# Moving weight splitting and squares off VectorE, and a new order of the jobs of a head pair, in an eight-core attention and MoE kernel

## The chip, the cores and the metric

The kernel runs on all 8 cores of one Trainium2 chip as one program. A time is the device time in microseconds of the slowest core. Engines are named as in the profile: PE is TensorE, ACT is ScalarE, DVE is VectorE, POOL is GpSimd, SP is SyncE.

## What is computed

Two transformer layers with adaptive layer norms. The change touches layer 0 alone, in its attention, over 4 sequences of 1024 tokens with 128 channels and 16 heads of 64:

```python
h = _layernorm(x, axis=-1) * (1 + ca) + sa
x = x + ga * _L0_attn_ref(h, ...)
# _L0_attn_ref:
qkv = jnp.einsum('bsd,dthe->bsthe', x, w_qkv) + b_qkv
scores = jnp.einsum('bqhe,bkhe->bhqk', q, k) / jnp.sqrt(jnp.float32(head_dim))
scores = scores - 1000000000.0 * (1.0 - causal)
weights = jax.nn.softmax(scores, axis=-1)
answers = jnp.einsum('bhqk,bkhe->bqhe', weights, v)
out = jnp.einsum('bqhe,hed->bqd', answers, w_out) + b_out
```

Behind it come a layer norm, a mixture of 8 experts with weights `w1`, `w2` (hidden width 512), and layer 1, which are as they were. The variances of the tokens for that layer norm, and the split of the expert weights into a high and a low fp16 half, are computed beside attention 0.

## The kernel before

`attention0` handles 4 batches times 8 pairs of heads, that is 32 pairs, in slots. Slot i attends pair i (12 score units), closes pair i-1 (its last two values units, the sums of its probabilities, the output projection) and prepares pair i+1 (q, k, v, the row maxima, and the shift, which turns the negative maxima). Slot -1 only prepares, slot 32 only closes.

Within a slot the work goes by a list written out by hand, `ORDER` (line 731). TensorE, ScalarE and VectorE each walk it in this order and take the part that is theirs, so a job that waits holds everything that stands behind it on its engine. The list's entries:

- `("q",)`, `("k",)`: projections of the next pair, in fp16, three products each. ScalarE writes the high half (L1107), VectorE the low one (L1238), and with the low half the bank is free.
- `("v",)`: eight 128-wide blocks (L1005 to L1007), copied by ScalarE (L1118).
- `("max", k, c)`: raw scores of row tile k against key chunk c for the maxima (L1014), 12 a slot, reduced by VectorE, masked on the diagonal (L1250) or plain (L1253). Behind the last one VectorE takes the maximum of both halves (L1257) and its negative (L1261), `minus_max`.
- `("shift",)`: turns `minus_max` (L1021); ScalarE copies it (L1123).
- `("score", u)`: unit u of the scores, keys by queries, in 64x128 tiles, one for each head of the pair (L959 to L975). ScalarE takes the exponential (L1095). Units 0 and 1 land in the buffer `total`, the others in a ring of four buffers `probs`. GpSimd adds them to `total` in order of u (L1204), but starts only when the values of units 0 and 1 have been multiplied.
- `("values", u)`: probabilities times values in fp32, in 128x64 tiles (L985). Units 10 and 11 are done in the following slot, as `("earlier", 10)` and `("earlier", 11)`. Behind the latter ScalarE copies the result out (`o_raw`, L1102).
- `("sum",)`: column sums of `total` (L1052), which needs all of GpSimd's adds. VectorE turns them, takes eight reciprocals (L1274), turns them back (L1278) and scales `o_raw` to `normed` (L1284).
- `("out",)`: output projection of `normed` in fp32 (L1058), added into `xT` by VectorE (L1332).

All results but those of values go to three PSUM banks in strict rotation: a job waits for the reader of the third job ahead of it. A score's bank is freed by its exponential, the others by the last reader of the bank.

`background(i)` adds jobs behind `("v",)` in some slots: `h` (four transposes, making the modulated tokens of the next batch; slots 2, 3, 10, 11, 18, 19), `gate` (slot 1), `raw` (raw router logits; slots 13, 21, 29) and `tokens` (slots 9, 12, 17, 20, 25, 28): four transposes of finished tokens, whose means and sums of squares are taken by VectorE on its own (from line 1310).

In slots 0 to 15 one of 16 parts of the expert weights is split: ScalarE scales it into the high half behind `W_AFTER_ACT` (L1130), VectorE makes the low half behind `W_AFTER_DVE` (L1342), and SyncE then loads the next part into the raw buffer. GpSimd also scales tokens (L1153; slots 4, 12, 20) and adds a bias to `xT` (L1181; slots 6, 14, 22) between its adds, behind the adds of units 3, 5, 7 and 9. In slot 32, 20 matmuls stand behind the sums that only keep TensorE busy (L1075).

Of the kernel before, what the change touches and what calls it, by code (L numbers as in the profile page):

```python
# [14 lines left out]
P = 128  # L15
BATCH = 4
SEQ = 1024
CH = 128
TOK = BATCH * SEQ
CHUNK = 512  # L20
# [6 lines left out]
OWN_TILES = SEQ // P  # L27
# [20 lines left out]
WS = 16.0  # L48
# [674 lines left out]
def unit(u):  # L723
# [8 lines left out]
    ("k",), ("q",), ("score", 0), ("earlier", 10), ("sum",), ("earlier", 11), ("score", 1), ("score", 2), ("score", 3), ("score", 4),  # L732
    ("values", 0), ("values", 1), ("max", 7, 0), ("max", 3, 0), ("out",), ("score", 5), ("max", 5, 0), ("values", 2), ("max", 1, 0),
    ("max", 4, 1), ("values", 3), ("score", 6), ("max", 6, 1), ("values", 4), ("score", 7), ("max", 5, 1), ("score", 8),
    ("max", 2, 0), ("values", 5), ("score", 9), ("max", 4, 0), ("max", 7, 1), ("v",), ("max", 0, 0), ("values", 6), ("max", 6, 0),
    ("score", 10), ("values", 7), ("values", 8), ("values", 9), ("score", 11), ("shift",),
# [20 lines left out]
W_AFTER_ACT, W_AFTER_DVE = ("score", 1), ("max", 5, 0)  # L757
# [81 lines left out]
def attention0(nc, chip):  # L839

    SCALE = 1.0 / (float(np.sqrt(DH0)) * WS * WS)
    with ExitStack() as ctx:
# [39 lines left out]
        max_ready = sem("max_ready")  # L882
        minus_ready = sem("minus_ready")
# [196 lines left out]
        def _(act):  # L1080
            def slot(i, order, turn):
                nxt, n_par = i + 1, (i + 1) % 2
                for x in order:
# [25 lines left out]
                    elif x[0] == "h":  # L1109
# [4 lines left out]
                                             scale=chip.mod[:, 0, CA, batch:batch + 1], bias=chip.mod[:, 0, SA, batch:batch + 1]).then_inc(h_high_ready, 1)  # L1114
                    elif x[0] == "v":
# [11 lines left out]
                    if x == W_AFTER_ACT and 0 <= i < W_PARTS:  # L1127

                        act.wait_ge(w_loaded[i % 2], 16 * (i // 2 + 1))
                        nc.scalar.mul(w_part(0, i), w_raw[i % 2][:], WS).then_inc(w_high_ready, 1)  # L1130

# [13 lines left out]
        def _(pool):  # L1145
# [37 lines left out]
            def slot(i, order, turn):  # L1183
# [10 lines left out]
                for u in range(2, NU):  # L1194
# [9 lines left out]
                    nc.gpsimd.tensor_tensor(acc, acc, probs_of(i, u), ALU.add).then_inc(added, 1)  # L1204
                    if u % 2 and u < 10:
# [18 lines left out]
        def _(dve):  # L1224
            link = Link(dve, dve_chain)

            def run_job(x, turn, i):
# [77 lines left out]
                elif x[0] == "tokens":  # L1305
# [5 lines left out]
                    link(nc.vector.tensor_scalar(mean4[:], mean4[:], 1.0 / CH, None, ALU.mult))  # L1311
                    nc.vector.tensor_tensor(centred4[:], turned_x, mean4[:].unsqueeze(2).broadcast_to([P, CHUNK // P, CH]), ALU.subtract)\
                        .then_inc(free, 1)

                    dve.wait_ge(free, turn.frees)
                    link(nc.vector.tensor_tensor(centred4[:], centred4[:], centred4[:], ALU.mult))
# [928 lines left out]
```

## Time and profile before

| | us |
|---|---|
| median of 3 runs | 1437.14 (1432.91 to 1556.38) |
| the profiled execution | 1431.97, with a span of 1430.2 on its slowest core |
| spans of the eight cores | 1423.5 to 1430.2 |

| engine | busy us | share of the span |
|---|---|---|
| PE | 1267.6 | 89% |
| DVE | 1004.3 | 70% |
| POOL | 786.2 | 55% |
| ACT | 714.2 | 50% |

The busy time of PE counts each matmul until its result has left the array, so matmuls that follow each other overlap, and short gaps between them do not show as idle time. Attention 0 runs from about 49 to 1062 us of the span. A slot is counted here from the first shift matmul (L1021) of the one to that of the next; slot 1 starts at 99.01 us, slot 31 at 1018.99.

### The profile page before, as it was taken

What the parts mean: (1) busy time and instruction counts of PE and PEld (TensorE: products, weight loads), DVE (VectorE), ACT (ScalarE), POOL (GpSimd) and SP (SyncE); (2) the same over time, 40 slices, a digit from 0 to 9 for tenths busy, and PEclk for the clock granted to TensorE, in tenths of its full rate; (3) what the DMA queues carried; (4) which work ended last, traced back from release to release, by engine and by line L of the source; (5) the groups of instructions that cost most, each with busy time, mean ns of one, the idle gap of its engine ahead of it and who ended that gap; (6) DMA issues with size and microseconds to landing.
All of it is one profiled execution on the core that took longest, in us unless ns stands there. A gap on an engine that the chain in (4) does not pass through costs nothing. (4 is left out here: it accounts for less than half of the span.)

```text
span 1430.2 us, 25369 instructions; the slowest of 8 cores (1423.5 to 1430.2 us)
## 1 busy us (share of the span) xinstructions
PE 1267.6 (89%) x9706; PEld 525.0 (37%) x9706; DVE 1004.3 (70%) x2242; ACT 714.2 (50%) x964; POOL 786.2 (55%) x557
## 2 busy tenths in 40 slices
PE   2499999999999999999999999999978994699788
PEld 2233333433333344443444433434333431122233
DVE  3757777777877777677776777777526996777245
ACT  2155444454544444554444544455417862277576
POOL 0445657654455656546666466654626861855256
PEclk9899999999999999999999999999978997699979
DMA  7000000000000000000000000000000002111000
GB/s 217 24 9 9 8 9 16 9 8 9 8 8 9 8 9 1 1 2 1 1 1 2 2 1 1 2 1 1 2 1 1 1 1 83 50 33 35 1 1 8
DMA packets 11371, 21.20 MB, mean 15 GB/s; under 512 B 1116, under 2 KB 5468, under 8 KB 10996
## 3 DMA queue, kind: packets, MB, share of 16 engines
q1 hardware_dynamic: 7092, 17.49, 3.9%
q10 hardware_dynamic: 4160, 2.10, 0.6%
q8 instruction: 78, 1.28, 0.4%
q14 instruction: 41, 0.34, 0.1%
HBM read 19.32 MB, written 0.26 MB: 14 GB/s over the span
## 5 line engine op out<-in xcount | busy, mean ns | idle before, releaser
L1204 POOL TENSOR_TENSOR total<-total,probs 128x1024 f32<-128x1024 f32 (+2 forms) x320 | 550.7, 1721 | 418.5 <-PE o L985 317.4
L1095 ACT ACTIVATE probs<-pair_banks 128x1024 f32<-128x1024 f32 (+2 forms) x320 | 239.3, 768 | 395.0 <-PE pair_banks L975 385.3
L1250 DVE CUSTOM_DVE_ANT_0 masked<-pair_banks,consts_sb 128x256 bf16<-128x256 f32 (+3 forms) x512 | 225.9, 485 | 52.0 <-PE pair_banks L1014 50.0
L985 PE MATMUL o<-probs,values 128*64 128x512 f32 (+3 forms) x1280 | 252.1, 490 | 0.0
L1253 DVE TENSOR_REDUCE maxima<-pair_banks 128x2 f32<-128x1024 f32 x128 | 156.6, 1223 | 53.3 <-PE pair_banks L1014 53.2
L1014 PE MATMUL pair_banks<-k_high,q_high 64*128 64x512 f16 (+3 forms) x768 | 114.3, 335 | 30.4 <-DVE maxima L1250 26.1
L1591 POOL TENSOR_TENSOR hidden_low<-active,hidden_high 128x512 f16<-128x512 f32 x100 | 116.3, 1168 | 38.1 <-ACT hidden_high L1569 30.9
L959 PE MATMUL pair_banks<-q_high,k_high 64*128 64x512 f16 (+3 forms) x768 | 129.0, 333 | 6.3 <-DVE h L1292 2.3
L975 PE MATMUL pair_banks<-shift,shift_rows 64*128 64x512 f16 (+3 forms) x768 | 126.7, 326 | 0.3 <-ACTq L1126 0.3
L963 PE MATMUL pair_banks<-q_low,k_high 64*128 64x512 f16 (+3 forms) x768 | 126.8, 327 | 0.0
L961 PE MATMUL pair_banks<-q_high,k_low 64*128 64x512 f16 (+3 forms) x768 | 126.8, 327 | 0.0
L1238 DVE SCALAR_TENSOR_TENSOR k_low<-pair_banks,bqk,k_high 128x1024 f16<-128x1024 f32 x32 | 41.1, 1284 | 111.0 <-ACT k_high L1107 111.0
L985 PEld LDWEIGHTS o<-probs,values 128*64 128x64 f32 x1280 | 69.5, 136 | 89.3 <-issue 47.6
L2088 DVE TENSOR_REDUCE quad_maxima<-wide 128x1 f32<-128x1024 f32 x64 | 75.8, 1220 | 25.1 <-PE wide L1897 25.1
L959 PEld LDWEIGHTS pair_banks<-q_high,k_high 64*128 64x128 f16 x768 | 37.4, 94 | 148.6 <-issue 66.8
L1577 ACT ACTIVATE active<-hidden,cols 128x512 f32<-128x512 f32 x100 | 68.8, 689 | 25.4 <-PE hidden L1503 19.9
L1014 PEld LDWEIGHTS pair_banks<-k_high,q_high 64*128 64x128 f16 x768 | 32.5, 95 | 132.3 <-DVE maxima L1250 51.6
L1967 ACT ACTIVATE probs<-scores 128x512 f32<-128x512 f32 x128 | 69.0, 601 | 21.8 <-PE scores L1942 21.4
L1058 PE MATMUL pair_banks<-normed,w_out 128*128 128x512 f32 x128 | 64.7, 628 | 2.6 <-DVE normed L1284 2.6
L1095 ACT ACTIVATE total<-pair_banks 128x1024 f32<-128x1024 f32 x64 | 65.4, 1024 | 0.6 <-PE pair_banks L975 0.6
L1274 DVE RECIPROCAL compact<-sums_turned 32x16 f32<-32x16 f32 x256 | 62.7, 245 | 4.1
L1118 ACT COPY values<-pair_banks 128x1024 f32<-128x1024 f32 x32 | 32.4, 1012 | 61.4 <-PE pair_banks L1007 61.4
(316 smaller groups left out, 2504.2 us busy)
## 6 DMA issues: line engine op xcount, KB each, us to landing
w_raw<-in_w SPq DMA_DIRECT2D x16, 256.0 KB, 2.7
mlp_raw<-in_up SPq DMA_DIRECT2D x9, 256.0 KB, 2.7
mlp_raw<-in_down SPq DMA_DIRECT2D x9, 256.0 KB, 2.7
xT<-in_xT SPq DMA_DIRECT2D x1, 2048.0 KB, 19.5
tokens<-in_L_attn_x ACTq DMA_DIRECT2D x3, 512.0 KB, 27.3
w_qkv_raw<-in_w_qkv SPq DMA_DIRECT2D x3, 512.0 KB, 15.5
rope_sb<-in_rope SPq DMA_DIRECT2D x1, 1536.0 KB, 6.4
wmod<-in_wmod SPq DMA_DIRECT2D x1, 768.0 KB, 10.3
```

The costliest lines, as they stand in the source:

```text
L959: pe.matmul(out[:, s, 0:n], k_high[par][rows, keys], q_high[par][rows, here], start=True, stop=False)
L961: pe.matmul(out[:, s, 0:n], k_low[par][rows, keys], q_high[par][rows, here], start=False, stop=False)
L963: pe.matmul(out[:, s, 0:n], k_high[par][rows, keys], q_low[par][rows, here], start=False, stop=False)
L975: pe.matmul(out[:, s, 0:n], chip.shift_rows[rows, :], shift[par][rows, here], start=False, stop=True).then_inc(score_ready, 1)
L985: pe.matmul(o_psum[DH0 * s:DH0 * (s + 1), c, q0 - c * CHUNK:q0 - c * CHUNK + n], v[i % 2][:, j, s, :], probs_of(i, u)[:, s, :], start=(j = ...
L1014: first, ins = (pe.matmul(out[:, s, 0:n], q_high[par][rows, k * P:(k + 1) * P], k_high[par][rows, c * CHUNK:c * CHUNK + n], start=True, st ...
L1095: nc.scalar.activation(probs_of(i, u), src[:, :, 0:unit(u)[3]], ACT.Exp, scale=SCALE).then_inc(probs_ready, 1)
L1204: nc.gpsimd.tensor_tensor(acc, acc, probs_of(i, u), ALU.add).then_inc(added, 1)
L1250: nc.vector.tensor_tensor_reduce(masked[turn.bank][:, s, 0:n], src[:, s, 0:n], const(chip, "mask_strip")[:, CHUNK - n:], 1.0, LOWEST, ALU. ...
L1253: nc.vector.tensor_reduce(maxima[:, :, c, k:k + 1].rearrange("p s k -> p (s k)"), src[:], AX_X, ALU.max).then_inc(free, 1)
L1591: nc.gpsimd.tensor_tensor(low[t % RING][:], active[t % RING][:], high[t % RING][:], ALU.subtract).then_inc(low_ready, 1)
L2088: nc.vector.tensor_reduce(maxima[:, j, k:k + 1], wide[job.bank][:], AX_X, ALU.max).then_inc(wide_free[job.bank], 1)
```

## The change

The order of the jobs is rewritten. The weights' low half is made by GpSimd behind its add of unit 8, from a raw part that ScalarE has scaled in place; ScalarE's two multiplies stand behind values 2. Of a `tokens` job VectorE keeps the means (now negated), and ScalarE takes the squares, with the mean as its bias and the sums as accumulator output.

```diff
 ORDER = [
-    ("k",), ("q",), ("score", 0), ("earlier", 10), ("sum",), ("earlier", 11), ("score", 1), ("score", 2), ("score", 3), ("score", 4),
-    ("values", 0), ("values", 1), ("max", 7, 0), ("max", 3, 0), ("out",), ("score", 5), ("max", 5, 0), ("values", 2), ("max", 1, 0),
-    ("max", 4, 1), ("values", 3), ("score", 6), ("max", 6, 1), ("values", 4), ("score", 7), ("max", 5, 1), ("score", 8),
-    ("max", 2, 0), ("values", 5), ("score", 9), ("max", 4, 0), ("max", 7, 1), ("v",), ("max", 0, 0), ("values", 6), ("max", 6, 0),
-    ("score", 10), ("values", 7), ("values", 8), ("values", 9), ("score", 11), ("shift",),
+    ("q",), ("k",), ("earlier", 10), ("earlier", 11), ("sum",), ("score", 0), ("score", 1), ("score", 2), ("score", 3), ("score", 4),
+    ("max", 2, 0), ("values", 0), ("values", 1), ("max", 5, 1), ("score", 5), ("max", 4, 0), ("values", 2), ("max", 7, 1),
+    ("score", 6), ("max", 3, 0), ("values", 3), ("score", 7), ("max", 6, 0), ("values", 4), ("max", 7, 0), ("score", 8),
+    ("max", 6, 1), ("values", 5), ("score", 9), ("max", 5, 0), ("values", 6), ("values", 7), ("max", 0, 0), ("score", 10),
+    ("max", 1, 0), ("values", 8), ("values", 9), ("max", 4, 1), ("score", 11), ("v",), ("shift",), ("out",),
 ]
...
-W_AFTER_ACT, W_AFTER_DVE = ("score", 1), ("max", 5, 0)
+W_AFTER_ACT = ("values", 2)
+W_UNIT_POOL = 8
...
+                    elif x[0] == "tokens":
+                        _, batch, c = x
+
+                        act.wait_ge(mean4_ready, 2 * batch + c + 1)
+                        for k in range(CHUNK // P):
+                            at = batch * OWN_TILES + c * (CHUNK // P) + k
+                            ins = nc.scalar.activation(centred4[:, k, :], src[:, 0, k * P:(k + 1) * P], ACT.Square, bias=mean4[:, k:k + 1],
+                                                       accum_out=chip.token_squares[:, at:at + 1])
+                        ins.then_inc(bank_free[turn[x].bank], 1)
...
                         nc.scalar.mul(w_part(0, i), w_raw[i % 2][:], WS).then_inc(w_high_ready, 1)
+
+                        act.wait_ge(w_high_ready, 2 * i + 1)
+                        nc.scalar.mul(w_raw[i % 2][:], w_raw[i % 2][:], WS).then_inc(w_high_ready, 1)
...
                     nc.gpsimd.tensor_tensor(acc, acc, probs_of(i, u), ALU.add).then_inc(added, 1)
+                    if u == W_UNIT_POOL and i < W_PARTS:
+
+                        pool.wait_ge(w_high_ready, 2 * (i + 1))
+                        nc.gpsimd.tensor_tensor(w_part(1, i), w_raw[i % 2][:], w_part(0, i), ALU.subtract).then_inc(w_low_ready, 1)
...
                     link(nc.vector.tensor_reduce(mean4[:], turned_x, AX_X, ALU.add))
-                    link(nc.vector.tensor_scalar(mean4[:], mean4[:], 1.0 / CH, None, ALU.mult))
-                    nc.vector.tensor_tensor(centred4[:], turned_x, mean4[:].unsqueeze(2).broadcast_to([P, CHUNK // P, CH]), ALU.subtract)\
-                        .then_inc(free, 1)
-
-                    dve.wait_ge(free, turn.frees)
-                    link(nc.vector.tensor_tensor(centred4[:], centred4[:], centred4[:], ALU.mult))
-                    at = batch * OWN_TILES + c * (CHUNK // P)
-                    link(nc.vector.tensor_reduce(chip.token_squares[:, at:at + CHUNK // P], centred4[:], AX_X, ALU.add))
+                    nc.vector.tensor_scalar(mean4[:], mean4[:], -1.0 / CH, None, ALU.mult).then_inc(mean4_ready, 1)
...
-                    if x == W_AFTER_DVE and 0 <= i < W_PARTS:
-
-                        dve.wait_ge(w_high_ready, i + 1)
-                        nc.vector.scalar_tensor_tensor(w_part(1, i), w_raw[i % 2][:], WS, w_part(0, i), ALU.mult, ALU.subtract)\
-                            .then_inc(w_low_ready, 1)
```

## Rows read from the trace of the kernel before

**Rows 1.** Spans and granted clock of the cores, the slowest.
```profile
core 4: 1430.2 us, clock 0.952
```

**Rows 2.** Busy time by stretches: length, engines, granted clock, DMA share, GB/s.
```profile
99.01:573.89 474.88, 445.32 (x3884) 187.51 (x3883) 360.10 (x811) 227.85 (x274) 273.43 (x171) 0.97 0.03 8
573.89:1018.99 445.10, 434.39 (x3898) 185.81 (x3897) 333.40 (x804) 220.34 (x257) 259.36 (x156) 1.00 0.01 1
285.24:317.30 32.06, 30.06 (x259) 12.52 (x257) 23.86 (x53) 14.99 (x18) 18.79 (x13) 0.95 0.03 9
513.72:542.32 28.60, 28.44 (x258) 11.97 (x256) 21.89 (x53) 14.99 (x18) 17.18 (x12) 1.00 0.01 1
602.54:633.62 31.08, 29.20 (x261) 12.37 (x262) 24.23 (x57) 15.18 (x18) 17.11 (x11) 1.00 0.00 1
633.62:663.47 29.85, 29.07 (x261) 12.35 (x261) 21.73 (x53) 14.74 (x17) 16.94 (x10) 1.00 0.01 2
724.42:754.70 30.28, 30.12 (x273) 13.80 (x273) 21.43 (x53) 14.06 (x16) 16.95 (x10) 1.00 0.01 2
871.71:900.35 28.64, 28.45 (x257) 12.00 (x258) 21.45 (x52) 14.06 (x16) 16.96 (x10) 1.00 0.01 1
```

**Rows 3.** Line L1342: duration in ns (min/median/max), first and last start.
```profile
L1342 DVE SCALAR_TENSOR_TENSOR w12T<-w_raw,w12T x16: 825/2798/2812, 86.4 to 560.1; 128x512 f16<-128x512 f32 x16
```

**Rows 4.** Timeline, slot 7: start, length, engine, line, [idle before, releaser].
```profile
305.58 0.34 PE L1014 MATMUL pair_banks<-k_high,q_high 64*128 64x384 f16 x2 [1.84 <-DVE maxima L1250]
```

**Rows 5.** Timeline of TensorE in slot 26, from scores over values to the output.
```profile
881.18 0.38 PE L975 MATMUL pair_banks<-shift,shift_rows 64*128 64x512 f16 x2
881.49 1.94 PE L985 MATMUL o<-total,values 128*64 128x512 f32 x8
...
883.89 1.98 PE L1058 MATMUL pair_banks<-normed,w_out 128*128 128x512 f32 x4
885.81 0.34 PE L959 MATMUL pair_banks<-q_high,k_high 64*128 64x384 f16 x2
```

**Rows 6.** Forms in slot 26 (busy, mean ns, idle before), then line L1204 overall.
```profile
L1204 POOL TENSOR_TENSOR total<-total,probs 128x1024 f32<-128x1024 f32 x4 | 9.4, 2354 | 10.9 <-PE o L985 10.6
...
L1204 POOL TENSOR_TENSOR total<-total,probs 128x768 f32<-128x768 f32 x2 | 3.6, 1815 | 0.2
...
L1095 ACT ACTIVATE probs<-pair_banks 128x256 f32<-128x256 f32 x2 | 0.8, 383 | 1.6 <-POOL total L1204 0.9 <-PE pair_banks L975 0.7
...
L1204 POOL TENSOR_TENSOR total<-total,probs x320: 717/1812/2809, 82.7 to 1045.1; 128x1024 f32<-128x1024 f32 x96, 128x768 f32<-128x768 f32 x32, 128x256 f32<-128x256 f32 x32
```

**Rows 7.** Timeline of ScalarE and VectorE, slot 26: the two halves of k.
```profile
873.65 1.11 ACT L1107 ACTIVATE k_high<-pair_banks,bqk 128x1024 f16<-128x1024 f32 x1 [0.28 <-PE pair_banks L939]
...
874.80 1.28 DVE L1238 SCALAR_TENSOR_TENSOR k_low<-pair_banks,bqk,k_high 128x1024 f16<-128x1024 f32 x1 [3.23 <-ACT k_high L1107]
```

**Rows 8.** Five lines by themselves: durations in ns (min/median/max), first and last start.
```profile
L1130 ACT ACTIVATE w12T<-w_raw x16: 622/622/632, 79.4 to 551.5; 128x512 f16<-128x512 f32 x16
...
L1591 POOL TENSOR_TENSOR hidden_low<-active,hidden_high x100: 1143/1156/1610, 1084.7 to 1421.7; 128x512 f16<-128x512 f32 x100
...
L1153 POOL TENSOR_TENSOR tokens<-tokens,token_inverse x12: 607/612/615, 48.6 to 478.3; 128x256 f32<-128x256 f32 x12
...
L1257 DVE TENSOR_TENSOR maxima<-maxima x32: 166/402/722, 68.6 to 1017.9; 128x8 f32<-128x8 f32 x32
...
L1261 DVE TENSOR_SCALAR minus_max<-maxima x32: 202/203/757, 68.8 to 1018.6; 128x16 f16<-128x16 f32 x32
```

**Rows 9.** Timeline of the end of attention 0 (slot 32).
```profile
1046.55 1.94 PE L1052 MATMUL pair_banks<-total,sum_ones 128*32 128x512 f32 x8 [4.91 <-POOL total L1204]
...
1054.15 0.65 PE L985 MATMUL o<-probs,values 128*64 128x256 f32 x4
...
1055.99 1.23 DVE L1284 TENSOR_TENSOR normed<-o_raw,inverse 128x1024 f32<-128x1024 f32 x1 [3.37 <-ACT o_raw L1102]
1057.36 3.19 PE L1058 MATMUL pair_banks<-normed,w_out 128*128 128x512 f32 x4 [2.56 <-DVE normed L1284]
```

More of the change, by code:

```diff
@@ L882, in attention0 @@
         max_ready = sem("max_ready")
+        mean4_ready = sem("mean4_ready")
         minus_ready = sem("minus_ready")
```

## The prediction

> **What bounds the kernel now.** I read the spans first: the profiled execution spans 1430.2 us and was timed at 1432.0; the runs' median is 1437.1, so sums against the trace can come out some 5 us under what is measured [rows 1]. Then the busy time by stretches, cut at the start of each shift projection: slots 1 to 15 take 474.9 us and slots 16 to 30 445.1, with TensorE busy 96% of both together [rows 2]. So attention 0 is the place, and TensorE its bound, except where it waits. A clean slot (16, 22 to 24, 26, 27, 30; also 6 and 14 of those with expert weights) takes 28.6 us with 0.2 us of true idle time. Slots that cost more, in the same view: 32.06 where an expert-weight part is split (slot 7), 31.08 with a token turn (17), 29.85 with an h turn (18), 30.28 with raw logits (21). Against 15 x 28.64 = 429.6 the second half carries 15.5 us: four token turns of 2.44, two h turns of 1.21 and two raw ones of 1.64. The first half carries 45.3, of which two token turns, four h turns and a raw one explain 11.4: 34 us are left, and only this half has expert weights.
>
> The 34 us are one pattern. The low half of a weight part, L1342, takes 825 ns at best and 2798 as a median of 16 [rows 3]: it begins while a GpSimd add runs and ends half a us after that add does. TensorE then stands 1.84 us in front of a maximum because VectorE has not freed its bank [rows 4], and in seven of these slots a stretch at half clock follows (0.95 granted over slot 7, 1.00 from slot 14 on) [rows 2].
>
> What the busy share hides is the change of tile shape. From the last 64x128 matmul of a score to the first 128x64 one of values 0.31 us pass, against 0.216 inside scores; and the output projection takes 1.92 us until the next score starts, where four passes of 0.43 are 1.72: 0.1 for its first pass, 0.1 to leave it [rows 5]. I take 0.1 for leaving the values too.
>
> **The change, part by part.**
> 1. Expert weights off VectorE. L1342 goes (16 x 2.8 us). ScalarE gets a second 512-wide multiply, 0.62 us like the first [rows 8], and does both after exp 5, where it waits for score 6: by the walk below exp 5 ends 1.6 us before exp 6 can start, and the pair takes 1.3. Behind the second multiply, which waits for the first, stand exp 6 and so the maximum that takes its bank; without the gap it would cost 1.3 x 16 = 21 us at worst. GpSimd gets a subtraction of the form of L1591, 1.16 us [rows 8], behind the add of unit 8; adds 9 to 11, and the sums that wait for them, come 1.2 us later. The sums then still have 0.7 us. The next load of the raw buffer, which SyncE starts after the subtraction, has over 30 us. Sum: -34 us, with the half-clock stretches in it; least -20.
> The row says 1156 ns here against 825 on VectorE alone. The Trainium skill (GPSIMD Engine Reference, 4.1 Engine selection) advises against this move: two-input elementwise work is about 2x slower there. By that factor, an estimate of 1.65 us, sums would have 0.2 us left and the total stays.
> 2. Squares off VectorE. A token turn costs 2.44 us a slot, of which an h turn's 1.21 (same four transposes and an eviction) bounds the TensorE part. The rest is VectorE: mean, scale, subtract (which frees the bank), square, reduce. After it, the bank waits for reduce and scale, then four 128-wide squares on ScalarE; no row has that form, the nearest is a 256-wide exp at 383 ns [rows 6], so about 1.5 us with a bias column, 2.3 if reading the accumulator costs 0.2 each. Behind the squares on ScalarE stand the shift's copy and q_high; the q projection waits for the squares' bank and then for that copy. Gain between 0 and 1.23 a slot; I take 0.6, 6 x 0.6 = 4 us. After attention 0 squares follow the exps of this stage with no table load between, so none is added.
> 3. The row. Old order: 24 shape changes in a slot; new order (v, shift, output, q, k, the last two values, sums, five scores, then maxima, scores and values in turn): 18. Removed are the separate score 0, the second values group around sums, the excursions to output and to v, and one values group. Six times 0.10 to 0.15 us, less 0.1 for a first fp32 pass that stays: 0.69 us a slot.
> 4. What waits in the new order. I walked a slot, t = 0 at the start of v, with stream times of [rows 5], evictions and reductions of [rows 6, 7], 0.2 to 0.3 us from the end of streaming to the reader's start and 0.06 from a reader's end to TensorE. v ends 1.35, shift 1.8, output 3.6, q 4.9, k 6.2 (its three banks are free at 2.7, 3.8 and 5.2, in time). k_high starts 0.2 behind k, k_low 0.03 behind that [rows 7]: k_low ends 9.0, score 1 may start 9.1, TensorE is there at 9.06. Scores end 12.65, V0 and V1 14.7. VectorE, after sums (transposes, eight reciprocals, normed: 5.3 us from 9.15), is free at 14.5 and starts its 12 us of maxima then; they end 27.6. GpSimd starts at 15.0: adds 2 to 6 are four of 2354 ns and one of 1815 with 0.08 between [rows 6], ending 26.5. Exp 10 needs add 6 (ring of four), score 11 needs exp 10's bank: 26.6 + 0.4 + 0.06 = 27.04, when TensorE is there at 26.94. Next v at 27.7.
> So TensorE's own length is 27.55, GpSimd's loop 27.66, and VectorE has about 1 us. Old own length by the same count: 28.15, so the old order lost 0.48 to small waits. I allow the new one 0.35: 27.9 a slot, a gain of 0.74, times 30 = 22 us. Ends: 0 (waits eat it) and 0.97, 29 us.
> 5. GpSimd's extras. In slots 4, 12, 20 it also scales tokens, four times 0.61 us (L1153 [rows 8]), in 6, 14, 22 it adds a bias, four shorter ones. Two of the four lie ahead of add 6, and the loop has no slack: +1.3 and +1.0, 3 x 2.3 = +7 us. In the old order the walk leaves over 2 us there, and slots 6 and 14 show no stall.
> 6. Ends. In the opening slot v stands behind the last maximum instead of beside VectorE's maxima: +1.5 us, given back in part in slot 0. In the tail the sums run at 1046.55, then 20 warming matmuls, then the last values at 1054.15, and only then o_raw; normed waits 3.4 us for it, the output starts 1057.36 [rows 9]. The new order has both values groups ahead of sums: normed follows the inverse, output starts about 3.2 us earlier, less 0.7 for a later V1. Together -2 us (-4 to +2).
>
> Sum: -34 - 4 - 22 + 7 - 2 = -55, rounded -56: 1432.0 - 56 = 1376 us.
>
> **The rivals.**
> A. As summed: 1366 (no small waits) to 1390 (only 20 from the weights). Chance 0.55.
> B. A small VectorE operation misses its gap. The max of halves (L1257) lasts 166 to 722 ns, and minus_max (L1261) once 757 instead of 203 [rows 8]: each waits out a running add. In the walk L1257 begins at 27.6, just before add 7 ends at 27.86; 0.25 us later it would meet add 8, 1.8 us long [rows 6], minus_max would come at 30.0, and shift start 1.0 us late. Over 30 slots +30: 1406; in half of them 1391. For it: a margin under 0.3. Against: shift has v (1.35 us) ahead of it. The Trainium skill (GPSIMD Engine Reference, 1. Specifications) names the cause, an SBUF interface shared with VectorE operations with two SBUF inputs or in a two-port mode; the trace agrees (2798 against 825 ns). Chance 0.22.
> C. The row does not do what it is there for: its evictions (ScalarE has v, shift, q, k in turn; k_low's end meets score 1 within 0.1 us) stop TensorE for the 0.7 it saves, and GpSimd's extras still cost 7. Then -34 - 4 + 7 - 2 = -33: 1399 to 1420. Chance 0.13.
> D. Slower: GpSimd becomes the bound. The loop V1, adds 2 to 6, exp 10, score 11, v has no slack. If the adds stretch (the longest took 2809 ns [rows 6]), TensorE stops once a slot before score 11, and behind such stops of 1.8 us the old trace mostly shows a half-clock stretch (slot 7 at 0.95 of 32 us [rows 2]: 3.4 us of it, 1.7 lost). 1.9 us of waiting a slot cancels the 56; at 2.0 + 1.7 it is +111 - 56 + 1432 = 1487. For it: the missing slack. Against: the adds last 2354 ns whatever VectorE does in clean slots. Chance 0.06.
> E. Better than A's end: 0.04.
>
> **The numbers.** Likeliest is A, 1376, its own range 1366 to 1390. The range that leaves out no more than 2 in 10 takes in B: 1362 to 1408. A change of 2% is 28.7 us, about what can be told from none: faster needs less than 1408.4. A, B nearly whole, E and a fifth of C give 0.82; the rest of C and a little of B, 0.12; D 0.06.
>
> **What would show it.** Clean slots, start of v to start of v, of 27.7 to 28.1 us (step 4), and weight slots like clean ones (step 1) with no half-clock stretch. Slots 4, 6, 12, 14, 20, 22 longer by about 1 us, with exp 10 waiting for GpSimd (step 5). Token slots at 29.5 to 30.5. In the tail normed right behind the inverse. Clean slots of 28.6 or more would make me wrong; TensorE waiting for minus_max means B, for q_low, k_low or the shift's copy C, for exp 10 with more than 1 us D.

## The result and the profile after

| | before | after |
|---|---|---|
| median of 4 runs, us | 1437.33 | 1368.79 (1362.56 to 1527.36) |
| ratio, 95% interval | | 0.950 [0.947, 0.953] |
| the profiled execution, us | 1431.97 | 1365.65 |
| its span on the slowest core | 1430.2 | 1363.8 |

The change takes 5.0% off the time. The forecast was 1376. Each median is of all four executions, of which one before (1556.38) and two after (1371.93, 1527.36) had cores of one die at a lower granted clock and took longer; the ratio is of the others, 1365.65 and 1362.56 among them. The page of the changed kernel, its parts 1 and 2 (busy time of each engine; granted clock of TensorE in 40 slices):

```profile
span 1363.8 us, 25410 instructions; the slowest of 8 cores (1348.1 to 1363.8 us)
...
PE 1243.5 (91%) x9706; PEld 527.1 (39%) x9706; DVE 965.1 (71%) x2208; ACT 729.6 (53%) x1028; POOL 798.9 (59%) x573
...
PEclk9899999999999999999999999999968876799989
```

VectorE has 39 us less work, GpSimd 13 and ScalarE 15 more, and TensorE's busy time fell by 24 though it does the same multiplications, since changes of tile shape and time at half clock are counted as busy. Cut as in [rows 2], core 3 of the profile after, with slots 1 to 15, slots 16 to 30, and then single slots: 7 (a weight part), 14 and 4 (weight part and GpSimd's extras), 17 (tokens), 11 (h), 21 (raw), 27 (clean):

```profile
94.05:519.69 425.64, 419.36 (x3882) 183.96 (x3880) 325.64 (x789) 239.02 (x305) 284.15 (x186) 1.00 0.03 10
519.69:945.53 425.84, 422.16 (x3900) 185.77 (x3898) 330.73 (x792) 223.95 (x289) 260.76 (x158) 1.00 0.01 2
263.05:290.68 27.63, 27.63 (x260) 12.00 (x258) 21.06 (x52) 15.56 (x19) 18.90 (x13) 1.00 0.04 11
463.75:492.06 28.31, 27.68 (x258) 11.99 (x258) 22.23 (x53) 14.65 (x18) 17.32 (x14) 1.00 0.04 10
178.18:207.13 28.95, 27.97 (x259) 12.07 (x256) 23.08 (x53) 15.99 (x20) 19.98 (x16) 1.00 0.04 10
547.29:575.36 28.07, 28.07 (x263) 12.42 (x261) 21.08 (x52) 14.65 (x18) 17.55 (x11) 1.00 0.01 2
375.27:403.75 28.48, 28.27 (x263) 12.45 (x261) 21.87 (x53) 16.23 (x21) 19.24 (x13) 1.00 0.03 10
660.97:690.84 29.87, 29.66 (x274) 13.71 (x272) 23.63 (x54) 16.68 (x26) 18.18 (x13) 1.00 0.01 2
832.36:859.96 27.60, 27.60 (x256) 12.00 (x257) 21.07 (x52) 13.77 (x17) 16.16 (x10) 1.00 0.00 1
```

Both halves now cost the same, 425.6 and 425.8 where 474.9 and 445.1 were, and a slot with a weight part costs what a clean one does, 27.63 against 27.60. The granted clock is 1.00, its upper level of 2.4 GHz, over both halves. Of the 66.4 us between the two spans, 68.5 went in slots 1 to 30 (919.98 to 851.48), 5.0 ahead of slot 1 (99.01 to 94.05) and 2.4 from slot 31 to the layer norm. The part behind attention 0, whose code is the same, took 9.5 back: on cores 2 and 3 it lasts 377.3 and 377.5 us, against 364.9 to 369.5 on the others. The spans and the granted clock of three cores after:

```profile
core 2: 1362.3 us, clock 0.948
core 3: 1363.8 us, clock 0.947
...
core 5: 1348.1 us, clock 0.964
```

The stretch by stretch view of cores 3 and 5 (the same window of both, the first line core 3) shows it as clock:

```profile
1000.00:1100.00 100.00, 96.02 (x375) 40.35 (x375) 73.99 (x265) 71.05 (x120) 67.19 (x58) 0.79 0.00 1
```
```profile
1000.00:1100.00 100.00, 96.45 (x428) 40.09 (x426) 86.13 (x267) 76.03 (x128) 74.45 (x64) 0.97 0.00 1
```

With the engine equally busy, core 3 gets through 375 matmuls and core 5 through 428: there the records of core 3 hold half clock (1.2 GHz) for 112.6 us on end.

What the row (the order of TensorE's jobs in a slot) now waits for shows in the timeline of ScalarE in slot 27 (exps of units 10 and 11), and in the waits of ScalarE over slots 1 to 30 (us in all, times, longest):

```profile
857.54 0.38 ACT L1097 ACTIVATE probs<-pair_banks 128x256 f32<-128x256 f32 x1 [2.05 <-POOL total L1218]
...
858.90 0.60 ACT L1097 ACTIVATE probs<-pair_banks 128x512 f32<-128x512 f32 x1 [0.97 <-POOL total L1218]
```
```profile
ACT probs L1097 <- POOL total L1218: 128.7, 95, 2.5
```

The late exps of the slot stand behind GpSimd's adds, through the ring of four probability buffers. TensorE hardly feels it in a clean slot, but there is no slack left.

### The profile page after: what moved, and what is told of

It reads as the page before. It is cut to its first block and busy times, and to the rows that moved or that the text cites. A ratio compares the mean times of both kernels' runs of the same rounds, so it can differ in the third digit from the quotient of the medians.

```text
span 1363.8 us, 25410 instructions; the slowest of 8 cores (1348.1 to 1363.8 us)
## 1 busy us (share of the span) xinstructions
PE 1243.5 (91%) x9706; PEld 527.1 (39%) x9706; DVE 965.1 (71%) x2208; ACT 729.6 (53%) x1028; POOL 798.9 (59%) x573
## 5 line engine op out<-in xcount | busy, mean ns | idle before, releaser
L1268 DVE CUSTOM_DVE_ANT_0 masked<-pair_banks,consts_sb 128x384 bf16<-128x384 f32 (+3 forms) x512 | 222.8, 486 | 31.9 <-PE pair_banks L1016 28.4
L987 PE MATMUL o<-probs,values 128*64 128x512 f32 (+3 forms) x1280 | 242.4, 482 | 0.4 <-ACT probs L1097 0.4
L1016 PE MATMUL pair_banks<-k_high,q_high 64*128 64x512 f16 (+3 forms) x768 | 128.2, 331 | 7.3 <-DVE maxima L1268 2.7
L1343 DVE SCALAR_TENSOR_TENSOR xT<-pair_banks,mod,xT 128x1024 f32<-128x1024 f32 x32 | 41.1, 1284 | 83.9 <-PE pair_banks L1060 83.9
L1016 PEld LDWEIGHTS pair_banks<-k_high,q_high 64*128 64x128 f16 x768 | 37.1, 93 | 112.3 <-issue 44.0
L1097 ACT ACTIVATE total<-pair_banks 128x1024 f32<-128x1024 f32 x64 | 62.0, 1021 | 28.6 <-PE pair_banks L977 28.6
L1256 DVE SCALAR_TENSOR_TENSOR q_low<-pair_banks,bqk,q_high 128x1024 f16<-128x1024 f32 x32 | 41.1, 1284 | 46.9 <-ACT q_high L1109 46.9
```

The costliest lines, as they stand in the source:

```text
L987: pe.matmul(o_psum[DH0 * s:DH0 * (s + 1), c, q0 - c * CHUNK:q0 - c * CHUNK + n], v[i % 2][:, j, s, :], probs_of(i, u)[:, s, :], start=(j = ...
L1016: first, ins = (pe.matmul(out[:, s, 0:n], q_high[par][rows, k * P:(k + 1) * P], k_high[par][rows, c * CHUNK:c * CHUNK + n], start=True, st ...
L1097: nc.scalar.activation(probs_of(i, u), src[:, :, 0:unit(u)[3]], ACT.Exp, scale=SCALE).then_inc(probs_ready, 1)
L1268: nc.vector.tensor_tensor_reduce(masked[turn.bank][:, s, 0:n], src[:, s, 0:n], const(chip, "mask_strip")[:, CHUNK - n:], 1.0, LOWEST, ALU. ...
```

## Experiments

All slot times below are from the profiled execution of the run named, start of the shift to start of the next. "Slots 1 to 30" is the range over the cores; before it is 915.7 to 920.2 (median 917.7), after 849.5 to 852.3 (median 850.5), so the change is worth 67 us there by the medians of the eight cores.

### The parts alone

**Weights alone**, in the old order: `W_UNIT_POOL` code and ScalarE's second multiply added to the kernel before, VectorE's low half taken out.

```diff
-W_AFTER_ACT, W_AFTER_DVE = ("score", 1), ("max", 5, 0)
+W_AFTER_ACT = ("score", 1)
+W_UNIT_POOL = 8
```

> The kernel before with one part of the change alone: the low half of the expert weights is made by GpSimd behind its add of unit 8 (ScalarE scales the raw part a second time, behind score 1, where its first multiply stands). The order of jobs and the token statistics are as before. Theory (VectorE is held by a running GpSimd add for 2.8 us, TensorE waits for the bank and mostly falls to half clock for a while): slots 0 to 15 lose their 34 us, ratio about 0.976, and the granted clock over slots 1 to 15 is 1.00. Rival (the stop is the bank rotation and only moves to the next late reader): under 10 us gained, ratio 0.993 or more.

Measured: ratio 0.981 [0.977, 0.985], slots 1 to 30 890.3 to 892.7: 26 us less by the medians, not 34. Slots 1 to 15, then slots 7 and 14, both with a weight part, on core 3:

```profile
99.36:546.84 447.48, 435.02 (x3883) 184.89 (x3883) 331.87 (x796) 237.35 (x288) 285.35 (x187) 1.00 0.03 10
276.37:305.00 28.63, 28.47 (x256) 11.99 (x257) 21.39 (x52) 15.14 (x18) 18.46 (x13) 1.00 0.03 10
488.51:518.20 29.69, 28.52 (x258) 12.01 (x257) 22.43 (x52) 16.23 (x20) 18.88 (x14) 1.00 0.01 1
```

The pattern that the prediction read is gone: slot 7 fell from 32.06 to 28.63, and on this core one half-clock stretch is left (slot 13); four cores have one and four none, where the cores of the kernel before had 4 to 7 each. But slots 6 and 14, where VectorE's low half did not hurt before (28.60 [rows 2]), rose to 29.69: GpSimd's extras and its subtraction come on top of each other there. The old order had room for either, not for both.

**Squares alone**, in the old order.

```diff
-                    link(nc.vector.tensor_scalar(mean4[:], mean4[:], 1.0 / CH, None, ALU.mult))
...
+                    nc.vector.tensor_scalar(mean4[:], mean4[:], -1.0 / CH, None, ALU.mult).then_inc(mean4_ready, 1)
```

> The kernel before with another part alone: the squares of the token statistics on ScalarE, four with accumulator output, order and weights as before. Theory (VectorE's five operations of such a turn, two of them held by running adds, are what costs 2.4 us a token slot, while ScalarE has room): six turns lose about 1.5 us each, 9 us in all, ratio 0.994. Rival of the prediction (squares hold the bank nearly as long): 0.6 us each, 4 us, ratio 0.997.

Measured: 0.998 [0.996, 0.999]. A token slot on core 7 (slot 17), and the timeline around the squares of another (slot 9):

```profile
600.26:631.00 30.74, 29.07 (x261) 12.36 (x261) 22.14 (x54) 16.11 (x25) 17.04 (x10) 1.00 0.01 2
```
```profile
378.52 0.37 ACT L1122 ACTIVATE centred<-pair_banks,mean 128x128 f32<-128x128 f32 x1 [0.42 <-DVE mean L1321]
...
378.79 0.19 ACT L1122 ACTIVATION_READ_ACCUMULATOR centred<-pair_banks,mean 128x1 f32 x1
...
379.81 0.21 ACT L1122 ACTIVATION_READ_ACCUMULATOR centred<-pair_banks,mean 128x1 f32 x1
380.08 0.23 PE L960 MATMUL pair_banks<-q_high,k_high 64*128 64x128 f16 x2 [0.78 <-ACT centred L1122]
```

A token slot went from 31.08 to 30.74. The four squares hold the bank for 1.5 us and TensorE waits 0.78 us for the last: each has its read of the accumulator, 0.2 us, partly beside the next square. The gain is 0.35 a token slot, 2 us in all.

**The order alone.** VectorE's low half stays, behind the maximum that stands where the old one stood.

```diff
 ORDER = [
-    ("k",), ("q",), ("score", 0), ("earlier", 10), ("sum",), ("earlier", 11), ("score", 1), ("score", 2), ("score", 3), ("score", 4),
...
+    ("q",), ("k",), ("earlier", 10), ("earlier", 11), ("sum",), ("score", 0), ("score", 1), ("score", 2), ("score", 3), ("score", 4),
...
-W_AFTER_ACT, W_AFTER_DVE = ("score", 1), ("max", 5, 0)
+W_AFTER_ACT, W_AFTER_DVE = ("score", 1), ("max", 4, 0)
```

> The kernel before with the new order alone; weights (behind the maximum 4, 0) and squares stay on VectorE. Theory (six changes of tile shape less, and fewer small waits): the slots without weights, tokens or other extras take 27.6 us instead of 28.6; in the 16 weight slots VectorE has no room behind the late sums, so these stay 30 us or more; in all about 1400 us, ratio 0.975 to 0.98. Rival (VectorE's room decides everything, the shape changes nothing): clean slots of 28.3 or more and a ratio of 0.99 or more.

Measured: 0.955 [0.952, 0.958], slots 1 to 30 855.6 to 857.0. That is 61 of the whole change's 67 us, far more than expected. A weight slot on core 7 (clean ones take 27.62), the line of the low half, and that of GpSimd's adds:

```profile
269.32:297.39 28.07, 27.78 (x260) 12.00 (x258) 21.97 (x53) 14.87 (x18) 18.17 (x12) 1.00 0.04 11
```
```profile
L1342 DVE SCALAR_TENSOR_TENSOR w12T<-w_raw,w12T x16: 681/681/682, 85.7 to 516.6; 128x512 f16<-128x512 f32 x16
...
L1204 POOL TENSOR_TENSOR total<-total,probs x320: 721/1817/2739, 83.5 to 982.1; 128x1024 f32<-128x1024 f32 x96, 128x768 f32<-128x768 f32 x32, 128x256 f32<-128x256 f32 x32
```

The instruction that took 2798 ns in the median before [rows 3] takes 681 every time, and nothing of it was changed but its place: at `("max", 4, 0)` VectorE comes to it in the last 0.1 us of an add. It ends 0.58 to 0.59 us after that add; in the kernel before, where it begins some 90 ns into an add in most slots, it ends 0.55 us after it, so the two durations differ by the wait for the add. The other side pays as well: the add that follows begins 0.18 us after the low half and takes 2.73 us where this form takes 2.35 [rows 6], in all 16 slots. A weight slot costs 0.45 more than a clean one instead of 2 to 3.4 (32.06 in slot 7 with its half-clock stretch, 30.59 in slot 15).

**Was that the order or luck of the place?** The changed kernel with the low half back on VectorE, one place further up.

```diff
-W_AFTER_ACT = ("values", 2)
-W_UNIT_POOL = 8
+W_AFTER_ACT, W_AFTER_DVE = ("score", 1), ("max", 2, 0)
```

> The changed kernel with the low half of the weights back on VectorE, behind the maximum 2, 0, where by the walk an add of 2.35 us has just begun (in the run with the new order alone it stood behind the maximum 4, 0 and met the last 0.1 us of an add: 0.68 us each, 0.45 us a slot). Theory (the cost is the wait for the running add, so it depends on the place): L1342's operation takes about 2.5 us and each of 16 slots 2 to 2.5 us more than the changed kernel's, 32 to 40 us. Rival (the new order hides it wherever it stands): under 10 us in all.

Measured: 0.965 [0.956, 0.973], slots 1 to 30 874.4 to 877.4, 24 us above the changed kernel by the medians: less than the 32 to 40 expected, and far above the rival's 10. Weight slot and line, core 7:

```profile
274.45:303.77 29.32, 27.72 (x257) 11.93 (x257) 23.87 (x53) 14.28 (x18) 17.96 (x12) 1.00 0.03 10
```
```profile
L1345 DVE SCALAR_TENSOR_TENSOR w12T<-w_raw,w12T x16: 687/2602/2614, 80.2 to 530.1; 128x512 f16<-128x512 f32 x16
```

It was the place. Here it waits out an add again, 2602 ns, and a weight slot takes 1.7 us more. So what the move to GpSimd is worth depends on where the instruction would stand otherwise: about 6 us (against the order alone), 24 (here) or 26 (old order). The Trainium skill (GPSIMD Engine Reference, 1. Specifications) names an SBUF interface shared with VectorE; the trace agrees, and adds that the VectorE instruction waits for the whole rest of the running add (it begins 0.3 us into an add of 2.35 us and ends 0.55 us behind it).

**Squares back on VectorE**, all else as changed (the diff of the squares alone, reversed).

> The changed kernel with the squares of the token statistics back on VectorE; order and weights stay changed. Theory after the second run (moving the squares alone gave 0.35 us a turn; what the turns lost in the new order came from their place in the row): slots 1 to 30 grow by 0 to 2 us, no difference that can be timed. Rival, as predicted and more (the squares' move is worth 1.5 us a turn): 9 us more.

Measured: 0.947 [0.940, 0.954], slots 1 to 30 850.1 to 850.4 on six cores, 851.9 and 853.8 on two: the changed kernel's own. In the new order the squares' move is worth nothing.

### The loop through GpSimd

**The subtraction ahead of add 6** instead of behind add 8, where the prediction has the loop without slack.

```diff
-W_UNIT_POOL = 8
+W_UNIT_POOL = 5
```

> The changed kernel with one number changed: GpSimd makes the low half of the weights behind its add of unit 5 and not of unit 8, so ahead of add 6, for which exp 10 waits. Theory of the GpSimd loop (values 1, adds 2 to 6, exp 10, score 11, no slack): each of 16 slots grows by the operation, 1.2 us, 19 us in all, ratio to the kernel before 0.963 where the changed kernel has 0.950. Rival (the loop has room, only the sums wait for GpSimd): no change against the changed kernel, under 4 us.

Measured: 0.962 [0.958, 0.967], slots 1 to 30 863.9 to 869.4, which is 13 to 19 us above the changed kernel's median. Weight slot 7 on core 1 (its clean slots stay at 27.61):

```profile
274.41:303.02 28.61, 27.70 (x260) 11.99 (x258) 22.05 (x52) 15.59 (x19) 18.90 (x13) 1.00 0.04 10
```

Of the subtraction's 1.16 us, 1.0 comes out as slot length. The loop has next to no slack, as walked. In slots 4 and 12, where GpSimd's extras come on top, TensorE waits 1.9 us for the exp, and on seven of the eight cores a stretch of 3.4 us at half clock follows: what rival D describes, in two slots instead of all.

**A fifth probability buffer**, which cuts the loop.

```diff
-PROBS_RING = 4
+PROBS_RING = 5
```

> The changed kernel with five buffers instead of four in the ring of probabilities, so that exp 10 waits for add 5 and no longer for add 6. Theory (GpSimd's loop sets the six slots in which it also scales tokens or adds a bias, 28.3 and 28.9 us against 27.6): these slots fall to 27.6 to 27.8, 5 us in all; clean slots stay at 27.55 to 27.6, because TensorE's own work is as long. Rival (the extras delay the sums or contend with VectorE): the six slots stay as they are.

Measured: 0.949 [0.943, 0.955], slots 1 to 30 846.9 to 852.9. Slots 14 and 27, core 3:

```profile
464.85:492.66 27.81, 27.68 (x259) 11.98 (x258) 22.23 (x53) 14.73 (x19) 16.92 (x14) 1.00 0.04 11
...
832.22:859.74 27.52, 27.52 (x260) 11.96 (x258) 21.07 (x52) 14.41 (x17) 17.07 (x11) 1.00 0.01 1
```

A clean slot falls by 0.08 only, to TensorE's own length (the walk had 27.55): the loop and TensorE were within a tenth of each other. Slot 14, 28.31 before this edit, loses 0.5. But other slots grow: slot 7 takes 27.8 on four cores and 28.8 on the other four, where it took 27.6, and `minus_max` waits for an add in 3 to 12 slots of a core. No gain can be told in the time.

**GpSimd's extras behind its last add.**

```diff
-                    if u % 2 and u < 10:
+                    if u == NU - 1:
...
+                        for k in range(4):
```

> The changed kernel with GpSimd's four token or bias operations of the slots 4, 6, 12, 14, 20 and 22 moved behind the add of unit 11; nothing else is changed. Theory: as with five buffers, the six slots fall to about 27.6 and 5 to 6 us are gained over the changed kernel, a version better than both. Rival (what counts is the total on GpSimd, not its place): no gain, since the next slot's adds start later.

Measured: 0.944 [0.940, 0.948], median 1354.45, slots 1 to 30 845.5 to 850.8. Slots 6, 14 and 22 are clean ones again, 27.6. Slot 14 of core 1 is one of the exceptions (0 to 14 slots of a core), in which `minus_max` takes up to 1869 ns:

```profile
461.44:489.97 28.53, 27.75 (x259) 12.00 (x258) 22.95 (x53) 15.38 (x19) 17.30 (x12) 1.00 0.03 10
```

With the version below in which the race is taken away, this is the best one run; it keeps all of the change and its median is ahead of both kernels. Its interval overlaps that of the change; of the 14 us between the medians, the slots account for 2 to 5, and this profile has no core with the long half-clock stretch behind attention 0. So the extras' place is worth a few us, not 14.

### The small instruction against the add

Rival B's event is in the profile after, in 2 to 9 of the slots 0 to 30 of a core (4, 9, 3, 5, 7, 3, 2 and 7 on cores 0 to 7). The line of `minus_max`, then VectorE and TensorE at the end of slot 23 on core 3, where it happens, and VectorE in slot 27, where it doesn't:

```profile
L1279 DVE TENSOR_SCALAR minus_max<-maxima x32: 202/204/1866, 67.2 to 944.5; 128x16 f16<-128x16 f32 x32
```
```profile
745.47 0.17 DVE L1275 TENSOR_TENSOR maxima<-maxima 128x8 f32<-128x8 f32 x1
745.67 1.85 DVE L1279 TENSOR_SCALAR minus_max<-maxima 128x16 f16<-128x16 f32 x1
...
747.67 0.61 PE L1023 MATMUL pair_banks<-ident,minus_max 128*128 128x128 f16 x8 [0.77 <-DVE minus_max L1279]
```
```profile
858.89 0.20 DVE L1279 TENSOR_SCALAR minus_max<-maxima 128x16 f16<-128x16 f32 x1
```

In the slots where it waits, `minus_max` is issued 7 to 13 ns after add 8 has begun; issued up to 4 ns after it, or ahead of it, it takes 0.2 us. Where it waits it lasts as long as the add, and the shift comes 0.77 us late; such a slot takes 28.53 instead of 27.60. Before, it never took more than 757 ns [rows 8].

**The race taken away:** the version with the extras last, in which add 8 waits until `minus_max` is done.

```diff
+                    if u == 8 and i < BATCH * PAIRS - 1:
+
+                        pool.wait_ge(minus_ready, i + 2)
```

> The version with the extras behind add 11, and besides GpSimd waits for minus_max before its add of unit 8, so that the two can't collide. Theory (the small operation that gives minus_max loses a race by some 10 ns in 1 to 11 slots of a core, waits 1.86 us for a running add, and the shift, the row and the next slot come 0.9 us later): no minus_max over 0.3 us, every core's slots 1 to 30 at 845 to 846 us where that version has 845.5 to 850.8; the slowest core gains up to 5 us. Rival (the wait shows but v ahead of the shift covers it): no core changes by over 1 us. A cost of the new wait would be adds 8 to 11 up to 0.25 us later, with 0.7 us to spare.

Measured: 0.943 [0.938, 0.949], slots 1 to 30 847.5 to 848.1. The line of `minus_max`, core 1:

```profile
L1283 DVE TENSOR_SCALAR minus_max<-maxima x32: 202/203/206, 70.9 to 944.7; 128x16 f16<-128x16 f32 x32
```

The losses are gone on every core, and all cores now take the same time in these slots, within 0.6 us; the best core without the wait was at 845.5, the worst at 850.8. The add's wait costs the 2 us elsewhere, 0.34 in each slot behind a token turn and in slot 1. Rival B's mechanism is shown; ending it is worth 3 us to the cores that lost most and nothing that the time can tell.

### The row's shape

**Two more shape changes**, in the version with five buffers, by one maximum moved in between two values.

```diff
-    ("max", 1, 0), ("values", 8), ("values", 9), ("max", 4, 1), ("score", 11), ("v",), ("shift",), ("out",),
+    ("max", 1, 0), ("values", 8), ("max", 4, 1), ("values", 9), ("score", 11), ("v",), ("shift",), ("out",),
```

> The changed kernel with five ring buffers (so that GpSimd's loop is out of the way; its clean slots take 27.52 us) and with the last maximum put ahead of the last values unit: two changes of tile shape more, the same work. Theory (0.10 to 0.15 us for each change): clean slots of 27.72 to 27.80. Rival (a change costs nothing once waits are gone): 27.5.

Measured: 0.949 [0.938, 0.959], which tells nothing, but the clean slot of core 0 does:

```profile
831.41:859.19 27.78, 27.78 (x260) 11.91 (x257) 21.27 (x52) 14.40 (x17) 17.08 (x11) 1.00 0.01 1
```

27.78 against 27.52 (core 3, five buffers) with all else equal; the cores of either run agree within 0.01 in this slot, but for one that lost the race there. That is 0.128 us for a change. The prediction took 0.10 to 0.15.

**The output back in the middle**, behind values 1 and a maximum.

```diff
-    ("max", 2, 0), ("values", 0), ("values", 1), ("max", 5, 1), ("score", 5), ("max", 4, 0), ("values", 2), ("max", 7, 1),
+    ("max", 2, 0), ("values", 0), ("values", 1), ("max", 5, 1), ("out",), ("score", 5), ("max", 4, 0), ("values", 2), ("max", 7, 1),
...
-    ("max", 1, 0), ("values", 8), ("values", 9), ("max", 4, 1), ("score", 11), ("v",), ("shift",), ("out",),
+    ("max", 1, 0), ("values", 8), ("values", 9), ("max", 4, 1), ("score", 11), ("v",), ("shift",),
```

> The changed kernel with the output projection taken out of the row and put behind the maximum 5, 1, in the middle of scores and values. Theory (each change of tile shape costs 0.1 us, two more of them here): clean slots of 27.8 to 28.0 instead of 27.6; the slots with GpSimd's extras lose their 0.7 and 1.3 us, as TensorE then reaches score 11 some 2 us later; in all -3 to +6 us against the changed kernel. Rival (the row saves nothing by itself): clean slots of 27.6.

Measured: 0.963 [0.956, 0.969], slots 1 to 30 869.4 to 870.4, 19 to 20 us more than the changed kernel by its median: the total is outside both expectations. A clean slot, 27, and TensorE's waits over slots 1 to 30 (us in all, times, longest), core 1:

```profile
849.05:877.12 28.07, 27.90 (x259) 11.89 (x257) 21.40 (x52) 14.41 (x17) 17.04 (x11) 1.00 0.00 1
```
```profile
PE pair_banks L1023 <- DVE minus_max L1279: 9.1, 15, 1.3
PE pair_banks L961 <- DVEq L1260: 4.4, 17, 0.5
PE pair_banks L939 <- ACT centred L1123: 3.7, 6, 0.8
PE pair_banks L939 <- ACT values L1129: 1.3, 6, 0.2
```

The same view of the changed kernel, core 3:

```profile
PE pair_banks L961 <- ACT probs L1097: 3.4, 5, 0.8
PE pair_banks L1060 <- ACT values L1129: 2.6, 11, 0.5
PE pair_banks L1023 <- DVE minus_max L1279: 2.2, 4, 0.8
PE pair_banks L939 <- ACT centred L1123: 0.9, 2, 0.7
PE pair_banks L1054 <- POOL total L1218: 0.8, 1, 0.8
```

Between these two cores the slots differ by 17.9 us (869.4 and 851.5). Of that the waits, 18.5 against 9.9, are 8.6, and two shape changes of 0.128 in each of 30 slots are 7.7; some 2 us are not accounted for. The waits are of the kind that rival C had: the output's 1.9 us between the shift and q is what covers `minus_max` in the weight slots, the eviction of q's low half and the squares. I had expected the shape changes alone. So the output at the end of the row saves its two changes and covers four readers as well. `minus_max` meets a running add in nearly every slot here:

```profile
L1279 DVE TENSOR_SCALAR minus_max<-maxima x32: 203/674/1853, 68.3 to 964.2; 128x16 f16<-128x16 f32 x32
```

**The tail in its old order**, in the last slot only.

```diff
+    if i == BATCH * PAIRS:
+        order = [("earlier", 10), ("sum",), ("earlier", 11), ("out",)]
```

> The changed kernel with the last, closing slot alone in the old order: sums and the 20 warming matmuls ahead of the last values group. Theory: normed waits again for the copy of the last values; the stretch from the start of slot 31 to the next layer norm is 3 us longer than the changed kernel's 40.4. Rival (the earlier start of the output projection is taken back by a lower clock): no change.

Its three times (1367.92 to 1515.48) tell nothing here. In the trace, slot 31 to the layer norm takes 44.5 to 45.2 us against 39.9 to 41.1, some 4.5 us more where 3 were expected, and the output waits again, on core 2:

```profile
982.11 3.48 PE L1062 MATMUL pair_banks<-normed,w_out 128*128 128x512 f32 x4 [2.56 <-DVE normed L1304]
```

That is the 2.56 us of [rows 9]. In the changed kernel, core 3:

```profile
979.73 1.25 DVE L1296 STREAM_TRANSPOSE inverse<-compact 128x1024 f32<-128x1024 f32 x1
981.01 1.23 DVE L1302 TENSOR_TENSOR normed<-o_raw,inverse 128x1024 f32<-128x1024 f32 x1
982.38 2.27 PE L1060 MATMUL pair_banks<-normed,w_out 128*128 128x512 f32 x4 [0.66 <-DVE normed L1302]
```

The output's own four matmuls take 3.48 us there and 2.27 here, 1.2 more; the rest of the 4.5 was not taken apart.

## Why the prediction was right, and where it was not

The median, 1368.8, lies inside the likeliest case's own range (1366 to 1390), and 7 us under the forecast; the executions that the ratio is taken from, 1362.56 and 1365.65, lie just below that range and inside the wider one (1362 to 1408). The profiled executions give 66.4 us where the sum has 55 (the forecast took off 56). Behind that are three misses of the sum, two one way and one the other: slots 1 to 30 gave 68.5 instead of 53, the ends 7.4 instead of 2, and the unchanged part behind them took 9.5 on the slowest core, for which the sum has no term. That the number came out this near is luck in part: without the stretch of half clock the slowest core would have been core 1 (1358.6 us), and the execution an estimated 1360, under the whole range; three of the four executions with the squares back on VectorE, whose slots take as long, are at 1356.7 to 1357.1.

**Step 1, weights off VectorE (-34): the size held, its ownership failed.** With the whole change a weight slot costs 0.03 more than a clean one, and no half-clock stretch is left in slots 1 to 30: nothing of the 34 us remains. GpSimd's subtraction (L1222) takes 1152 ns in the median as costed from L1591 [rows 8]. The Trainium skill (GPSIMD Engine Reference, 4.1 Engine selection), with its factor of about two, would have had an estimated 1.65 from VectorE's 825 ns; the trace has a factor of 1.4 to that, and of 1.7 to the 681 ns that VectorE took in the order alone, both under the page's. But the step holds that the move earns this. The new order with VectorE's low half in its lucky place leaves only 0.45 us a slot of it, 7 us, and the move alone earns 26, in part since in the old order GpSimd's extras stand in the way. Taken singly the parts give 61, 26 and 2, some 90 where 67 are there. The prediction priced each edit against the kernel before and added them up.

**Step 2, squares (-4): mis-sized.** Alone they gave 2 us, 0.35 a turn against my 0.6, and in the new order 0. The token turns did get cheaper, to 28.07 against a predicted 29.5 to 30.5, and with what spills into the next slot to about 0.95 a turn where 2.44 were; but the run with the squares on VectorE has the same. The order did it. With the output moved away TensorE waits 0.6 us for the squares each time (3.7 us in six): it is the output that covers them. The bound of 0 was the true end here.

**Step 3, shape changes (0.10 to 0.15 each): right**, 0.128 measured. Its 0.69 us a slot and the 0.60 between the two own lengths of step 4 do not agree with each other; six changes at 0.128 are 0.77.

**Step 4, the walk: right; its allowance was the mis-sized term.** The walk gave 27.66 for GpSimd's loop and 27.55 for TensorE; clean slots take 27.60 to 27.63, and 27.52 with the loop cut. Exp 10 waits for add 6, 2.05 us of idle time, as walked. I then added 0.35 us for small waits, by what the old order lost; the new one loses under 0.05. That gave -22 in place of -31.

**Step 5, GpSimd's extras (+7): right in mechanism, one slot too many.** Slots 4 and 12 are 1.33 longer (predicted 1.3), slots 6, 14 and 22 0.70 (predicted 1.0), and TensorE's five waits for the exps in the view above, 3.4 us, are in these five slots. Slot 20 has no such extras at all: the line of the scaling shows 12 operations, the last at 478.3 us [rows 8], and slot 20 is far behind that. So the step comes to about 5 us. Moving the extras behind the adds takes slots 6, 14 and 22 to 0, the early subtraction puts 1.0 on every weight slot.

**Step 6, the ends (-2): the tail right, the opening mis-sized.** The tail gained 2.4 us where the step implies 2.5, with `normed` directly behind the inverse. Slot 1 begins 5.0 us earlier on the slowest cores of the two, 3 by the medians of all eight: the first shift starts where it did, at about 69 us, but slot 0 takes 25.6 by the median instead of 28.7. I had a loss of 1.5 in the opening and only part of it given back. The order alone has slot 0 at 26.6 and the weights alone at 28.5, so most of it is the order's; which of its jobs gained was not taken apart.

**The rivals.** B was right as a mechanism: a small VectorE operation misses its gap, each time for 0.93 us (I had 1.0), but in 2 to 9 slots of a core rather than in half or all. It was `minus_max` itself against add 8, not L1257 (which is held up to 1.0 us only in slots 4, 6, 12, 14 and 22, those with the extras), and it is decided within some 10 ns, where I wrote a margin of 0.25 us. With the output in the middle it is costlier, 9.1 us of waits on core 1. C fell with the clean slots at 27.60; its mechanism is there once the output no longer covers the evictions. D fell as well: adds did not stretch (2371 ns at most on core 3), and TensorE idles under 0.1 us in a clean slot; but the early subtraction shows how near it is, and an add that starts while the low half runs on VectorE does stretch, to 2.73 us.

**What stays open** is the stretch of half clock behind attention 0, on two neighbouring cores of the changed kernel. In their profiled executions, the versions with the squares back on VectorE and with the old tail have it on cores 0 and 1, the ten others and the kernel before on none. It costs these cores about 10 us and decides the span. Elsewhere only the mean clock of a core tells of it. By that, all five executions of the changed kernel on record have it on two or four cores (0.944 to 0.949, where the undisturbed ones have 0.960 or more), some executions of four more versions have it (five buffers, output in the middle, low half back on VectorE, two more shape changes), and the kernel before has pairs of cores at 0.938 to 0.944 in three of the seven executions measured beside the five buffers. So it does not look like the change's own, but no run was made to find its cause. Some 2 us of the output's place, too, are unexplained.

## What to carry to other kernels

Where two parts of a change remove the same wait, price them together, or price the second on the kernel that the first leaves: singly they gave some 90 us, together 67. A walk of one period with durations from the trace was good to 0.1 us in 27.6, and better than the allowance put on top of it. Before moving an instruction to a slower engine because it waits out another engine's work, try it in another place: 2798 ns became 681 by standing next to another job.

## What was not expected of the hardware

- A VectorE instruction of 128x512 with two inputs takes 681 ns or about 2600 to 2800, by whether a GpSimd add is about to end or has just begun: either way it ends 0.55 to 0.59 us after the add. An add of 2.35 us that begins while it runs takes 2.73.
- The 200 ns of `minus_max` become 1866 when it is issued 7 to 13 ns after an add, and stay 200 when it is issued up to 4 ns after it.
- A square with accumulator output on ScalarE, 128x128 from PSUM, takes 0.37 us and its read of the accumulator 0.2, with 0.34 from one to the next and the last read behind.
- Two cores of eight can stay at 1.2 GHz for 112.6 us in unchanged code while another, equally busy, has 0.97 granted over most of that time.
